# A convolution kernel's prologue: the first copy cut in two, a normalisation moved ahead of the second copy, and a load held back

## Chip, cores and metric

One core of a Trainium2 chip runs the kernel in one launch. The metric is the device time of one execution in microseconds (us), from runs of the whole kernel. Smaller is better. Engines are named as in the profile: PE is TensorE, DVE is VectorE, ACT is ScalarE, POOL is GpSimd and SP is SyncE; "PEq" or "SPq" is an engine's queue.

## What is computed

Each of 32 images of 32 channels (56 x 56, f32) is normalised per channel, convolved with a 7 x 7 kernel, and added to itself:

```python
def _gn(v, G=32, eps=1e-05):            # G equals the channel count
    m = jnp.mean(g, axis=(2, 3, 4), keepdims=True)
    s = jnp.var(g, axis=(2, 3, 4), keepdims=True)
    return ((g - m) / jnp.sqrt(s + eps)).reshape(v.shape)
...
kern = construct_kernel(weight, P)      # 9 weighted points per channel pair, spread bilinearly over 7 x 7
out = jax.lax.conv_general_dilated(x, kern, window_strides=STRIDE, padding=[(3, 3), (3, 3)], ...)
x = x + (out + bias[None, :, None, None])
```

## The kernel before

The work goes in 16 units of two images. The 128 partitions hold 4 groups of 32 channels; each group has every fourth row of the image, so a group has 14 rows. The convolution is done as nine streams (numbers 0 to 8): a stream is one combination of the even and odd columns and rows of the image or of their differences, and each takes 24 matmuls (`convolve`). A stream is held as two halves of 16 bits, a high one written by ACT (`high`) and a low one written by DVE (`low`), both in the tile xs. `BATCHES` says which streams one instruction makes: (0), (1, 2), (3), (4, 5), (6), (7, 8).

Half of a stream's matmuls read xs, the other half read xb, a copy of xs with the partition groups moved. POOL issues that copy as DMAs, three streams at a time, four DMAs (`shift(u, par, b)` for streams 3b to 3b+2); the semaphore shifted[par][b] counts their landing, and PE waits for it at streams 0, 3 and 6 of a unit.

What precedes the streams of a unit u, in order: SP loads x into xraw (a ring of four units); ACT sums it (`sums`), PE folds the sum over the groups (`mean` on PE), DVE writes negmean (`mean` on DVE); ACT sums the squares (`squares`), PE folds them (`variance`), DVE writes var (`spread`), ACT a root (`root`), DVE four small steps (`newton_step`) that end with scale and offset. Then the unit is normalised into xn: ACT does partitions 0 to 95 (`normalise`, L358), POOL partitions 96 to 127 (`normalise`, L794). DVE takes the differences e and d of xn (L489), then ACT and DVE make the streams.

After the matmuls, ACT adds the bias to stream 0's result (`middle`, tile m, L378), DVE combines the banks (`outs_0` to `outs_4`, L536), and SP stores the result. PE may not start stream 3 of a unit before `middle` of that unit is done.

The order on every engine is written out by hand; engines meet through semaphores alone. Each engine takes its own list in order, so an instruction that waits holds all behind it. Units 0 and 1 have lists of their own, since the 7 x 7 filter is made at the same time: `filter_sum`, `filter_high` (ACT, L428) and `filter_low` (DVE, L686), five of each, of which stream s needs those up to FILTER_OF[s]. PE runs matmuls on zeros (`warm`) where it would stand idle there. From unit 2 on, loops repeat one pattern.

Of the kernel before, what the change touches and what calls it, by code (L numbers as in the profile page):

```python
# [8 lines left out]
ROWS = SIDE // GROUPS  # L9
PER = 2  # L10
UNITS = BATCH // PER
# [5 lines left out]
SLOTS = ROWS + 1  # L17
# [14 lines left out]
NS = len(STREAMS)  # L32
# [14 lines left out]
def build(nc, x, weight, P, bias, out):  # L47
# [8 lines left out]
    with ctx:  # L56
# [6 lines left out]
        def sem(name):  # L63
            return ctx.enter_context(nc.semaphore(name))
# [92 lines left out]
        zeros_built = sem("zeros_built")  # L157
        xn_zeroed = sem("xn_zeroed")
        ends_zeroed = sem("ends_zeroed")
        hats = sem("hats")  # L160
        diag_ready = sem("diag_ready")
        cols_ready = sem("cols_ready")
# [122 lines left out]
        @block.sync  # L285
        def _(sp):
            def load(u, r, groups=range(GROUPS)):
                for m in range(PER):
                    for g in groups:
                        fetch(sp, u, r, m, g)  # L290

            def store(u, par):
                sp.wait_ge(combined, OUTS * u + OUTS)
                for m in range(PER):
                    for g in range(GROUPS):
                        put(sp, u, par, m, g)

            load(0, 0, (0, 1))
            load(1, 1)
            sp.dma_start(biascol[:, :], bias.rearrange("(a c b) -> a c b", a=1, b=1)  # L300
                         .broadcast_to([GROUPS, CH, 1])).then_inc(bias_loaded, DMA)
            load(2, 2)
            load(3, 3)
            with sp.Fori(0, UNITS // RING - 1) as it:
                for h in range(RING):
                    u = it * RING + h
                    sp.wait_ge(seeded, 2 * u + 2)
                    sp.wait_ge(last_group_normalised, NORMS * u + NORMS)
                    load(u + RING, h)
                    store(u, h % 2)  # L310
            for u in range(UNITS - RING, UNITS - 1):
                store(u, u % 2)
            last_store(sp, 0)
            sp.wait_ge(stored[0], LOAD * (UNITS // 2))
            sp.wait_ge(stored[1], LOAD * (UNITS // 2 + 1))

        @block.scalar
        def _(act):
# [109 lines left out]
                act.activation(flat(w[:, 0, dst]), flat(src), ACT.Copy).then_inc(whi_ready, 1)  # L428

            high(0, 0, *BATCHES[0], first=True)  # L430
            high(0, 0, *BATCHES[1], first=True)
            squares(1, 1)
            filter_high(0)
            filter_high(1)
            seed(0, 0, 0, first=True)
            high(0, 0, *BATCHES[2], first=True)
# [2 lines left out]
            filter_high(2)  # L439
            high(0, 0, *BATCHES[4], first=True)  # L440
            filter_high(3)
            high(0, 0, *BATCHES[5], first=True)
            normalise(1, 1, first=True)
            act.wait_ge(bias_loaded, DMA)
            middle(0, first=True)
            high(1, 1, *BATCHES[0], first=True)
# [28 lines left out]
        def _(dve):  # L475
# [224 lines left out]
            low(0, 0, *BATCHES[0])  # L700
            filter_sum(1, sums4[:, 2:4], kern[:, 0:2], kern[:, 2:4])
            low(0, 0, *BATCHES[1])
            differences(0, 0)
            filter_low(0)
            spread(1)
            second_differences(0, 0)
            newton_step(1, 1)
# [9 lines left out]
            differences(1, 1)  # L717
            outs_0(0)
            low(1, 1, *BATCHES[0])
            mean(2, 0)  # L720
            low(1, 1, *BATCHES[1])
            filter_low(4)
            outs_1(0)
            second_differences(1, 0)
            spread(2)
# [17 lines left out]
        @block.gpsimd  # L743
        def _(pool):
            for t in range(2):
                pool.dma_start(pts[:, t, :], P[t:t + 1].rearrange("t c (a k) -> (t c a) k", a=CHUNKS)
                               ).then_inc(points_loaded, DMA)
            pool.dma_start(wnat[:, :], weight.rearrange("o c k -> o (c k)")).then_inc(weights_loaded, DMA)
            pool.memset(ident[:, :], 0.0).then_inc(ident_built, 1)
            pool.wait_ge(ident_built, 1)  # L750
            pool.affine_select(out=ident[:, :], in_=ident[:, :], compare_op=ALU.not_equal, fill=1.0,
                               base=0, pattern=[[-1, CH]], channel_multiplier=1).then_inc(ident_built, 1)
            for n in range(8):
                j, q = n // 2, n % 2
                pool.memset(offs[:, 16 + n:17 + n], -float(4 * q + j)).then_inc(offs_built, 1)
            pool.memset(own[:, :], 0.0).then_inc(own_built, 1)
            for n in range(CHUNKS):
                pool.wait_ge(own_built, n + 1)
                pool.affine_select(out=own[:, :], in_=own[:, :], compare_op=ALU.not_equal, fill=1.0,
                                   base=-n, pattern=[[-CHUNKS, CH]], channel_multiplier=1).then_inc(own_built, 1)  # L760
            pool.memset(eye[:, :], 0.0).then_inc(eye_built, 1)
            for n, k in enumerate(range(1 - GROUPS, GROUPS)):
                cut = eye[:, 32 * max(k, 0):128 + 32 * min(k, 0)]
                pool.wait_ge(eye_built, n + 1)
                pool.affine_select(out=cut, in_=cut, compare_op=ALU.not_equal, fill=1.0, base=32 * min(k, 0),
                                   pattern=[[-1, 128 - 32 * abs(k)]], channel_multiplier=1).then_inc(eye_built, 1)
            for b in range(THIRDS):
                pool.memset(xb[:, :, 3 * b + 2, 1, SLOTS - 1], 0.0).then_inc(ends_zeroed, 1)

            def shift(u, par, b):  # L770

                pool.wait_ge(hi_ready, NS * u + 3 * b + 3)
                pool.wait_ge(lo_ready, NS * u + 3 * b + 3)
                line = QS * PER
                run = 3 * 2 * SLOTS * line
                src = xs[:, par, 3 * b:3 * b + 3].rearrange("p s a n q m -> p (s a n q m)")
                dst = xb[:, par, 3 * b:3 * b + 3].rearrange("p s a n q m -> p (s a n q m)")
                for g in (0, 2, 1, 3):

                    past, k = divmod(WINDOW[g] + 2, GROUPS)  # L780
                    f = WINDOW.index(k)
                    pool.dma_start(dst[32 * g:32 * g + 32, 0:run - line * past],  # L782
                                   src[32 * f:32 * f + 32, line * past:run]).then_inc(shifted[par][b], DMA)

            def normalise(u):

                pool.wait_ge(newton, NEWTON * (u + 1))
                if u > 1:

                    pool.wait_ge(differenced, DIFFS * (u - 1))  # L790
                    pool.wait_ge(hi_ready, NS * (u - 1))
                    pool.wait_ge(lo_ready, NS * (u - 1))
                for m in range(PER):
                    pool.tensor_scalar(normalised_part(96, 128, u % 2, m),  # L794
                                       image(u % RING, m)[96:128, :].rearrange("p (n w k) -> p k n w", n=ROWS, k=2),
                                       scale[96:128, m:m + 1], offset[96:128, m:m + 1], ALU.mult, ALU.add
                                       ).then_inc(last_group_normalised, 1)

            pool.wait_ge(ends_zeroed, THIRDS)
            pool.wait_ge(xn_zeroed, 6)  # L800
            normalise(0)
            for u in range(UNITS):
                shift(u, u % 2, 0)
                shift(u, u % 2, 1)
                if u + 1 < UNITS:
                    normalise(u + 1)
                shift(u, u % 2, 2)

        @block.tensor
        def _(pe):  # L810
# [65 lines left out]
                for n in range(count):  # L876
                    pe.matmul(ps_s[:, 0:N], zeros[:, 0:128], zeros[:, 0:N], start=True, stop=True)

            warm(12)
            variance(1)  # L880
            warm(8)

            def convolve(u, par, s, nth, first_row=0, end=ROWS, into=None):
                i, j = STREAMS[s]
                pe.wait_ge(whi_ready, FILTER_OF[s])
                pe.wait_ge(lo_ready, NS * u + s + 1)
# [3 lines left out]
                for c, (n, q, t) in enumerate(order):  # L890
                    if n == 2 and order[c - 1][0] == 1:
                        pe.wait_ge(wlo_ready, FILTER_OF[s])
                    wide = min(QW, width(s) - q)
                    for p, xs_or_xb in ((HALF, xs), (0, xb)):
                        if c == 0 and p == 0 and s % 3 == 0:
                            pe.wait_ge(shifted[par][s // 3], SHIFTS * (nth + 1))
                        moving = xs_or_xb[:, par, s, n % 2, t + first_row:t + end, q:q + wide, :]
                        last = pe.matmul(into[p:p + HALF, :, 0:PER * wide], w[:, n // 2, s, q, t, :],  # L898
                                         moving.rearrange("p n q m -> p n (q m)"),
                                         start=fresh and c == 0, stop=c == len(order) - 1,  # L900
                                         skip_group_check=not fresh)
                last.then_inc(conv_done, 1)

            def step(u, par, nth, stats, first=False, last=False):
                for s in range(NS):
# [20 lines left out]
                    if s == 7:  # L926
                        pe.wait_ge(seeded, 2 * u + 2)
                    if not last or s < 6:
                        convolve(u, par, s, nth)
                if last:  # L930
                    for h, (a, b) in enumerate(PARTS):
                        for s in range(6, NS):
# [31 lines left out]
```

## Time and profile before

| what | value |
|---|---|
| median of 3 runs | 309.94 us (307.97 to 313.49) |
| the profiled execution | 310.6 us, of which 308.8 us are its span, first to last instruction |
| PE busy | 291.3 us, 94% of the span |
| DVE, ACT, POOL busy | 84%, 67%, 46% of the span |
| mean granted TensorE clock | 0.982 of full speed |
| moved by DMA | 59.10 MB |

Times in the rows below count from the start of the span. "Busy" rows of PE overlap, since matmuls are pipelined; the spacing of their starts is what one costs. An entry in square brackets is idle time of the engine ahead of that row, and what ended it.

### The profile page before, as it was taken

To read this page: it belongs to the slowest core of one execution; us is meant where nothing else is said; L and a number is where in the kernel's file an instruction comes from. 1 tells how busy PE (TensorE), PEld (TensorE's weight loads), DVE (VectorE), ACT (ScalarE), POOL (GpSimd) and SP (SyncE) were. 2 spreads that over 40 slices of the span, in tenths; PEclk is the share of its full clock that TensorE was granted. 3 is DMA by queue.
4 is the path that set the end of the run, shared out by engine and by line. 5 is a ranking of instruction groups with operands and counts; after the bars stand their busy time and mean duration, and the time that the engine had idled before them with its cause. 6 is when DMAs were issued, how large, how long until landed. Compare 5 with 4: busy or idle time off the path is not lost.

```text
span 308.8 us, 9928 instructions
## 1 busy us (share of the span) xinstructions
PE 291.3 (94%) x3527; PEld 198.9 (64%) x3527; DVE 259.9 (84%) x426; ACT 208.0 (67%) x328; POOL 142.8 (46%) x256
## 2 busy tenths in 40 slices
PE   6955997999999999999999999999999999999991
PEld 3733675666666666666666666666666666666681
DVE  4599688989899898989898989989898989897241
ACT  3687676869687695959686968769595968470300
POOL 6134628273645455372828364545546282825000
PEclk9897999999999999999999999999999999999997
DMA  8968735699999999999999999999999986769605
GB/s 143 152 128 201 174 91 139 155 217 210 232 207 229 242 207 229 213 233 221 211 216 226 221 216 214 210 223 236 224 209 232 204 196 164 174 164 232 150 2 107
DMA packets 128383, 59.10 MB, mean 191 GB/s; under 512 B 122196, under 2 KB 122196, under 8 KB 128356
## 3 DMA queue, kind: packets, MB, share of 16 engines
q1 hardware_dynamic: 115268, 24.90, 45.1%
q0 software_dynamic: 9312, 33.04, 41.2%
q10 hardware_dynamic: 3776, 0.80, 1.4%
q8 instruction: 15, 0.25, 0.4%
q14 instruction: 12, 0.10, 0.1%
HBM read 12.88 MB, written 12.85 MB: 83 GB/s over the span
## 4 chain that ended last, share of the span: by engine, by line
PE 89%; DVE 3%; DMA 2%; POOL 2%; issue 2%; ACT 0%; DVEq 0%; POOLq 0%; ACTq 0%
PE ps_eo L898 29%; PE ps_x L898 21%; PE ps_s L898 21%; PE ps_y L898 14%; DMA xb<-xs 1%; DMA wnat<-L_conv_weight 1%; PE ps_eo L862 1%; POOL xb L782 1%; DVE xs L532 1%; PE ps_x L862 1%; DVE e L489 1%; PE ps_stat L828 1%; POOL xn L794 1%; PE ps_x L845 1%; DVE sums L681 0%
## 5 line engine op out<-in xcount | busy, mean ns | idle before, releaser
L782 POOL DMA_DIRECT2D xb<-xs x192 | 93.7, 494 | 132.1 <-DVE xs L532 126.2
L898 PE MATMUL ps_eo<-xs,w 128*64 128x392 f16 (+2 forms) x576 | 98.2, 323 | 0.1
L898 PE MATMUL ps_eo<-xb,w 128*64 128x392 f16 (+2 forms) x576 | 98.0, 323 | 0.0
L898 PEld LDWEIGHTS ps_eo<-xs,w 128*64 128x64 f16 x576 | 61.6, 109 | 26.7 <-DVE part L536 0.4
L898 PE MATMUL ps_s<-xb,w 128*64 128x392 f16 (+2 forms) x396 | 70.6, 328 | 3.2 <-DMA xb<-xs 3.2
L898 PE MATMUL ps_s<-xs,w 128*64 128x392 f16 (+2 forms) x396 | 70.7, 328 | 1.8 <-ACT m L378 1.8
L898 PE MATMUL ps_x<-xb,w 128*64 128x392 f16 (+1 forms) x402 | 69.2, 324 | 0.0
L898 PE MATMUL ps_x<-xs,w 128*64 128x392 f16 (+1 forms) x402 | 69.1, 324 | 0.0
L898 PEld LDWEIGHTS ps_eo<-xb,w 128*64 128x64 f16 x576 | 61.5, 109 | 1.8
L898 PEld LDWEIGHTS ps_s<-xs,w 128*64 128x64 f16 x396 | 43.2, 110 | 21.3 <-ACT m L378 2.2
L372 ACT ACTIVATE xs<-e 128x900 f16<-128x900 f32 x48 | 45.9, 956 | 13.2 <-DVE e L489 11.5
L898 PEld LDWEIGHTS ps_x<-xs,w 128*64 128x64 f16 x402 | 42.1, 109 | 18.3
L532 DVE TENSOR_TENSOR xs<-e,xs 128x900 f16<-128x900 f32 x48 | 52.3, 1090 | 0.0
L898 PE MATMUL ps_y<-xb,w 128*64 128x392 f16 (+1 forms) x288 | 49.2, 324 | 0.0
L898 PE MATMUL ps_y<-xs,w 128*64 128x392 f16 (+1 forms) x288 | 49.2, 324 | 0.0
L794 POOL TENSOR_SCALAR xn<-xraw,scale,offset 32x784 f32<-32x784 f32 x32 | 44.5, 1401 | 7.3 <-DVE offset L528 6.7
L898 PEld LDWEIGHTS ps_s<-xb,w 128*64 128x64 f16 x396 | 43.3, 111 | 5.0 <-DMA xb<-xs 3.5
L898 PEld LDWEIGHTS ps_x<-xb,w 128*64 128x64 f16 x402 | 42.1, 109 | 1.1
L898 PEld LDWEIGHTS ps_y<-xs,w 128*64 128x64 f16 x288 | 31.0, 109 | 13.6
L342 ACT ACTIVATE junk<-xraw,negmean 128x784 f16<-128x784 f32 x32 | 30.1, 941 | 12.3 <-DVE negmean L480 12.3
L358 ACT ACTIVATE xn<-xraw,offset,scale 96x784 f32<-96x784 f32 x32 | 34.9, 1146 | 1.6 <-DVE offset L528 1.5
L489 DVE TENSOR_TENSOR e<-xn 128x900 f32<-128x900 f32 x16 | 17.5, 1096 | 19.3 <-POOL xn L794 19.3
(100 smaller groups left out, 416.2 us busy)
## 6 DMA issues: line engine op xcount, KB each, us to landing
xb<-xs POOLq DMA_DIRECT2D x96, 168.8 KB, 3.8
xb<-xs POOLq DMA_DIRECT2D x96, 166.9 KB, 3.7
xraw<-x SPq DMA_DIRECT2D x124, 98.0 KB, 4.5
out<-result SPq DMA_DIRECT2D x120, 98.0 KB, 3.9
xraw<-x ACTq DMA_DIRECT2D x4, 98.0 KB, 4.1
out<-result SPq DMA_DIRECT2D x4, 56.0 KB, 2.3
out<-result ACTq DMA_DIRECT2D x4, 56.0 KB, 2.4
out<-result SPq DMA_DIRECT2D x4, 42.0 KB, 2.5
```

Source lines behind the costliest of these rows:

```text
L342: last = act.activation(junk[:, r % 2, m, :], image(r, m), ACT.Square, bias=negmean[:, r % 2, m:m + 1], accum_out=ssq[:, m:m + 1])
L358: act.activation(normalised_part(0, 96, r % 2, m), image(r, m)[0:96, :].rearrange("p (n w k) -> p k n w", n=ROWS, k=2), ACT.Identity, bias ...
L372: act.activation(halves(par, 0, s, count), stream(s, par), ACT.Copy).then_inc(hi_ready, count)
L489: dve.tensor_tensor(o, x0, x1, ALU.subtract).then_inc(differenced, 1)
L532: dve.tensor_tensor(halves(par, 1, s, count), stream(s, par), halves(par, 0, s, count), ALU.subtract).then_inc(lo_ready, count)
L782: pool.dma_start(dst[32 * g:32 * g + 32, 0:run - line * past], src[32 * f:32 * f + 32, line * past:run]).then_inc(shifted[par][b], DMA)
L794: pool.tensor_scalar(normalised_part(96, 128, u % 2, m), image(u % RING, m)[96:128, :].rearrange("p (n w k) -> p k n w", n=ROWS, k=2), sca ...
L828: last = pe.matmul(ps_stat[p:p + HALF, a:b], eye[:, p:p + HALF], moments[:, a:b], start=True, stop=True)
L845: pe.matmul(ps_x[:, n % 2, 0:N], zeros[:, 0:128], zeros[:, 0:N], start=True, stop=True)
L862: last = pe.matmul((ps_eo, ps_x)[n // 2][:, n % 2, 0:256], diag[:, k, 4 * n:4 * n + 4, :].rearrange("p g c -> p (g c)"), cols[:, k].rearra ...
L898: last = pe.matmul(into[p:p + HALF, :, 0:PER * wide], w[:, n // 2, s, q, t, :], moving.rearrange("p n q m -> p n (q m)"), start=fresh and ...
```

## The change

**POOL.** Unit 0's copy of streams 0 to 2 (four DMAs) becomes a copy of stream 0 alone (four, counted by a new semaphore first_stream_shifted) and one of streams 1 and 2 (four more, counted by shifted[0][0]). POOL's normalisation of unit 1 now stands behind those eight DMAs, ahead of the copy of streams 3 to 5; before, it stood behind that. One memset of the last row of stream 0's xb is new.

**PE.** Stream 0 of unit 0 waits for first_stream_shifted, stream 1 for shifted[0][0]. The zero matmuls ahead of `variance(1)` are 26 instead of 12, those behind it 6 instead of 8.

**ACT.** filter_high(0) comes ahead of the high half of streams 1 and 2; the normalisation of unit 1 comes ahead of the high half of streams 7 and 8 of unit 0.

**DVE.** filter_low(0) comes ahead of `differences(0, 0)`; unit 2's negmean comes behind unit 1's low half of streams 1 and 2 and filter_low(4).

**SP.** Ahead of the load of unit 3 it waits until shifted[0][0] is complete.

```diff
@@ SP
             load(2, 2)
+            sp.wait_ge(shifted[0][0], SHIFTS)
             load(3, 3)
@@ ACT
             high(0, 0, *BATCHES[0], first=True)
+            filter_high(0)
             high(0, 0, *BATCHES[1], first=True)
             squares(1, 1)
-            filter_high(0)
             filter_high(1)
...
             filter_high(3)
+            normalise(1, 1, first=True)
             high(0, 0, *BATCHES[5], first=True)
-            normalise(1, 1, first=True)
             act.wait_ge(bias_loaded, DMA)
             middle(0, first=True)
@@ DVE
             low(0, 0, *BATCHES[1])
+            filter_low(0)
             differences(0, 0)
-            filter_low(0)
             spread(1)
...
             low(1, 1, *BATCHES[0])
-            mean(2, 0)
             low(1, 1, *BATCHES[1])
             filter_low(4)
+            mean(2, 0)
             outs_1(0)
@@ POOL
+            pool.memset(xb[:, 0, 0, 1, SLOTS - 1], 0.0).then_inc(ends_zeroed, 1)
             def shift(u, par, b):
-
-                pool.wait_ge(hi_ready, NS * u + 3 * b + 3)
-                pool.wait_ge(lo_ready, NS * u + 3 * b + 3)
+                shift_streams(u, par, 3 * b, 3, shifted[par][b])
+
+            def shift_streams(u, par, s, count, done):
+
+                pool.wait_ge(hi_ready, NS * u + s + count)
+                pool.wait_ge(lo_ready, NS * u + s + count)
                 line = QS * PER
-                run = 3 * 2 * SLOTS * line
+                run = count * 2 * SLOTS * line
...
                     pool.dma_start(dst[32 * g:32 * g + 32, 0:run - line * past],
-                                   src[32 * f:32 * f + 32, line * past:run]).then_inc(shifted[par][b], DMA)
+                                   src[32 * f:32 * f + 32, line * past:run]).then_inc(done, DMA)
...
             normalise(0)
-            for u in range(UNITS):
+            shift_streams(0, 0, 0, 1, first_stream_shifted)
+            shift_streams(0, 0, 1, 2, shifted[0][0])
+            normalise(1)
+            shift(0, 0, 1)
+            shift(0, 0, 2)
+            for u in range(1, UNITS):
                 shift(u, u % 2, 0)
                 shift(u, u % 2, 1)
                 if u + 1 < UNITS:
                     normalise(u + 1)
@@ PE
-            warm(12)
+            warm(26)
             variance(1)
-            warm(8)
+            warm(6)
...
-                        if c == 0 and p == 0 and s % 3 == 0:
+                        if c == 0 and p == 0 and first and s == 0:
+                            pe.wait_ge(first_stream_shifted, SHIFTS)
+                        elif c == 0 and p == 0 and (s == 1 if first and s < 3 else s % 3 == 0):
                             pe.wait_ge(shifted[par][s // 3], SHIFTS * (nth + 1))
```

On POOL, before, from the normalisation of unit 0 on (L794 is a normalisation of one unit, L782 a DMA of a copy, with the elements of one partition):

```order
L794 TENSOR_SCALAR xn<-xraw,scale,offset 32x2x14x28 x2
L782 DMA xb<-xs 32x2670
L782 DMA xb<-xs 32x2700 x2
L782 DMA xb<-xs 32x2670 x2
L782 DMA xb<-xs 32x2700 x2
L782 DMA xb<-xs 32x2670
L794 TENSOR_SCALAR xn<-xraw,scale,offset 32x2x14x28 x2
L782 DMA xb<-xs 32x2670
```

In the changed kernel the same place reads so (L800 is the normalisation, L788 a copy's DMA):

```order
L800 TENSOR_SCALAR xn<-xraw,scale,offset 32x2x14x28 x2
L788 DMA xb<-xs 32x870
L788 DMA xb<-xs 32x900 x2
L788 DMA xb<-xs 32x870
L788 DMA xb<-xs 32x1770
L788 DMA xb<-xs 32x1800 x2
L788 DMA xb<-xs 32x1770
L800 TENSOR_SCALAR xn<-xraw,scale,offset 32x2x14x28 x2
L788 DMA xb<-xs 32x2670
L788 DMA xb<-xs 32x2700 x2
```

The first copy is eight small DMAs instead of four, and the second normalisation now stands between them and the copy of streams 3 to 5, the first row of four DMAs of 2670 and 2700 elements.

On ACT, before, from filter_high(2) to the first half of unit 1's stream 0 (L428 filter_high, L372 a high half, L358 the normalisation, L378 `middle`):

```order
L428 ACTIVATE w<-sums 128x2x256
L372 ACTIVATE xs<-d 128x450
L428 ACTIVATE w<-kern 128x512
L372 ACTIVATE xs<-e 128x2x450
L358 ACTIVATE xn<-xraw,offset,scale 96x2x14x28 x2
L378 ACTIVATE m<-ps_s,biascol,scales 128x392
L372 ACTIVATE xs<-xn 128x450
```

And in the changed kernel (L430, L374, L360 and L380):

```order
L430 ACTIVATE w<-sums 128x2x256
L374 ACTIVATE xs<-d 128x450
L430 ACTIVATE w<-kern 128x512
L360 ACTIVATE xn<-xraw,offset,scale 96x2x14x28 x2
L374 ACTIVATE xs<-e 128x2x450
L380 ACTIVATE m<-ps_s,biascol,scales 128x392
L374 ACTIVATE xs<-xn 128x450
```

The normalisation of unit 1 has gone ahead of the high half of streams 7 and 8, the only row here that writes xs from e.

## Rows read from the trace of the kernel before

**Rows 1.** Waits of PE over the whole span: us in total, times, longest:

```profile
PE ps_s L898 <- DMA xb<-xs: 3.2, 1, 3.2
PE ps_stat L828 <- ACT junk L342: 2.7, 1, 2.7
PE ps_s L898 <- ACT m L378: 1.8, 1, 1.8
```

**Rows 2.** Stretches: length, busy us of each engine, granted clock, DMA share, GB/s:

```profile
16.00:24.00 8.00, 4.70 (x32) 2.38 (x30) 7.88 (x13) 7.07 (x12) 2.93 (x6) 1.00 0.67 136
24.00:27.60 3.60, 0.39 (x4) 0.14 (x4) 3.50 (x8) 3.15 (x6) 0.24 (x1) 1.00 0.82 211
27.60:31.10 3.50, 3.50 (x24) 2.18 (x26) 3.50 (x6) 2.20 (x3) 2.69 (x5) 0.52 0.85 194
```

**Rows 3.** The chain that ended last, in order of time: start, us, what:

```profile
27.57 3.56 PE ps_s L898 x17
31.13 3.99 PE ps_eo L898 x42
...
43.39 0.16 DVE var L486
...
54.34 2.18 PE ps_s L898 x24
...
67.50 3.94 PE ps_eo L898 x48
```

**Rows 4.** PE in order of time: start, us, line, tile written and read:

```profile
17.54 2.15 PE L877 MATMUL ps_s<-zeros 128*128 128x392 f16 x12
...
35.11 0.33 PE L898 MATMUL ps_s<-xb,w 128*64 128x392 f16 x1
```

**Rows 5.** POOL in order of time:

```profile
15.05 2.12 POOL L794 TENSOR_SCALAR xn<-xraw,scale,offset 32x784 f32<-32x784 f32 x2 [6.74 <-DVE offset L528]
...
28.37 1.93 POOL L782 DMA_DIRECT2D xb<-xs  x4 [4.13 <-DVE xs L532]
30.34 3.27 POOL L794 TENSOR_SCALAR xn<-xraw,scale,offset 32x784 f32<-32x784 f32 x2
33.54 1.99 POOL L782 DMA_DIRECT2D xb<-xs  x4
```

**Rows 6.** POOL again, the first instruction of that second normalisation alone:

```profile
30.34 2.19 POOL L794 TENSOR_SCALAR xn<-xraw,scale,offset 32x784 f32<-32x784 f32 x1
```

**Rows 7.** DVE in order of time:

```profile
19.31 0.62 DVE L532 TENSOR_TENSOR xs<-xn,xs 128x450 f16<-128x450 f32 x1
...
25.49 0.16 DVE L528 TENSOR_TENSOR offset<-scale,negmean 128x2 f32<-128x2 f32 x1
...
26.71 1.09 DVE L532 TENSOR_TENSOR xs<-e,xs 128x900 f16<-128x900 f32 x1
...
29.86 0.69 DVE L686 TENSOR_TENSOR w<-kern,w 128x512 f16<-128x512 f32 x1
30.46 1.10 DVE L532 TENSOR_TENSOR xs<-e,xs 128x900 f16<-128x900 f32 x1
```

**Rows 8.** ACT in order of time:

```profile
19.49 0.95 ACT L372 ACTIVATE xs<-e 128x900 f16<-128x900 f32 x1 [0.90 <-DVE e L489]
...
26.96 0.61 ACT L428 ACTIVATE w<-kern 128x512 f16<-128x512 f32 x1
...
29.76 2.18 ACT L358 ACTIVATE xn<-xraw,offset,scale 96x784 f32<-96x784 f32 x2
...
45.53 0.85 ACT L334 ACTIVATE junk<-xraw 128x784 f16<-128x784 f32 x1
```

**Rows 9.** Issue to landing of the four copy DMAs issued from 28.37 on:

```profile
DMA to landing us min/median/max: 3.3/4.4/5.0
```

**Rows 10.** Issue to landing of the four copy DMAs issued from 33.54 on:

```profile
DMA to landing us min/median/max: 2.6/3.0/3.2
```

**Rows 11.** SP's x loads from 24 on: shortest, median, longest issue, first and last start:

```profile
L186 SPq DMA_DIRECT2D xraw<-x x8: 563/571/612, 24.2 to 29.6; - x8
```

More of the change, by code:

```diff
@@ L159, in build @@
         ends_zeroed = sem("ends_zeroed")
+        first_stream_shifted = sem("first_stream_shifted")
         hats = sem("hats")
@@ L768, in _ @@
                 pool.memset(xb[:, :, 3 * b + 2, 1, SLOTS - 1], 0.0).then_inc(ends_zeroed, 1)
+            pool.memset(xb[:, 0, 0, 1, SLOTS - 1], 0.0).then_inc(ends_zeroed, 1)
             def shift(u, par, b):
-                pool.wait_ge(hi_ready, NS * u + 3 * b + 3)
-                pool.wait_ge(lo_ready, NS * u + 3 * b + 3)
+                shift_streams(u, par, 3 * b, 3, shifted[par][b])
+            def shift_streams(u, par, s, count, done):
+                pool.wait_ge(hi_ready, NS * u + s + count)
+                pool.wait_ge(lo_ready, NS * u + s + count)
                 line = QS * PER
-                run = 3 * 2 * SLOTS * line
-                src = xs[:, par, 3 * b:3 * b + 3].rearrange("p s a n q m -> p (s a n q m)")
-                dst = xb[:, par, 3 * b:3 * b + 3].rearrange("p s a n q m -> p (s a n q m)")
+                run = count * 2 * SLOTS * line
+                src = xs[:, par, s:s + count].rearrange("p s a n q m -> p (s a n q m)")
+                dst = xb[:, par, s:s + count].rearrange("p s a n q m -> p (s a n q m)")
                 for g in (0, 2, 1, 3):
@@ L797, in normalise @@
                                        ).then_inc(last_group_normalised, 1)
-            pool.wait_ge(ends_zeroed, THIRDS)
+            pool.wait_ge(ends_zeroed, THIRDS + 1)
             pool.wait_ge(xn_zeroed, 6)
             normalise(0)
-            for u in range(UNITS):
+            shift_streams(0, 0, 0, 1, first_stream_shifted)
[4 more added lines that the diff above has]
+            for u in range(1, UNITS):
                 shift(u, u % 2, 0)
@@ L877, in warm, with convolve @@
                     pe.matmul(ps_s[:, 0:N], zeros[:, 0:128], zeros[:, 0:N], start=True, stop=True)
-            warm(12)
+            warm(26)
             variance(1)
-            warm(8)
-            def convolve(u, par, s, nth, first_row=0, end=ROWS, into=None):
+            warm(6)
+            def convolve(u, par, s, nth, first_row=0, end=ROWS, into=None, first=False):
                 i, j = STREAMS[s]
@@ L928, in step @@
                     if not last or s < 6:
-                        convolve(u, par, s, nth)
+                        convolve(u, par, s, nth, first=first)
                 if last:
```

## The prediction

> **What bounds the kernel now.** I read the waits of PE first, then granted clock by stretches, then the chain in order of time. PE is busy 94% of the span, and its list of waits has few entries [rows 1]: 2.7 us for ACT's squares of unit 1, 3.2 us for the first copy of xs into xb, 1.8 us for `middle` of unit 1, all in the first 55 us. From 54.34 us on PE runs into the end without a wait, one unit after the other, with 48 matmuls in 3.94 us, so 1.97 us a stream [rows 3]. So the prologue alone can change the time, and what counts is by how much PE's start at 54.34 us moves; every unit behind it moves along.
>
> The wait of 3.2 us costs more than itself. In the 3.6 us around it PE works 0.39 us; then the granted clock is 0.52, about the lower level of 1.2 GHz, for most of the next 3.5 us [rows 2]. Streams 0, 1 and 2 of unit 0 take 3.56 + 3.99 = 7.55 us there [rows 3]; at the rate of the later units they take 1.5 x 3.94 = 5.91 us. The slow clock costs 1.64 us. After the wait of 2.7 us, in the stretch from 16 to 24 us, the clock stayed at 1.00 [rows 2].
>
> So wait and slow clock together are 4.8 us, which the change aims at. What stands next behind them decides: PE's first xb matmul of stream 3 ran at 35.11 us [rows 4]. It needs the copy of streams 3 to 5, whose four DMAs went out from 28.37 us in 1.93 us, the last at about 29.8 [rows 5], with 5.0 us as the longest from issue to landing [rows 9]: landed at 34.8. PE was 0.3 us later than that. Whatever is won ahead of stream 3, PE can start stream 3 only 0.3 us earlier, unless this copy moves too.
>
> **The change part by part.** *First copy split.* Stream 0's low half ends at 19.93 [rows 7]. A copy's first issue comes 0.57 us behind the low half that it waits for (26.71 + 1.09 = 27.80, then 28.37 [rows 5, 7]), so the small copy goes out from 20.5, its last DMA at 22.0, and with 2.6 to 3.2 us to landing [rows 10] PE starts stream 0 at 24.6 to 25.2 instead of 27.57. The second four follow at 22.5 to 24.4 and land by 27.1, or by 28.9 with the 5.0 us of rows 9. Streams 1 and 2 then end at 31.1 to 32.9, while before stream 3 began at about 35. This gains 2 to 4 us up to stream 3. The four more issues cost POOL 1.9 us in time in which it waited for DVE.
>
> *Unit 1 normalised ahead of the second copy.* This is the term that decides. POOL has scale and offset at 25.65 [rows 7] and starts at about 25.9 (15.05 was also 0.24 us behind its offset). Its two instructions took 2.12 us for unit 0, but 3.27 us for unit 1 [rows 5]. The longer one is the first: started at 30.34, it took 2.19 us instead of 1.06 [rows 6], and ended 0.97 us after DVE's low half, which ran from 30.46 to 31.56 [rows 7]. It had been there since 30.34, while DVE was still in filter_low(3) (29.86 to 30.55), and yet did not come in between the two; it ran when DVE stopped. In the changed kernel POOL arrives at 25.9, and DVE works without a gap until the low half of streams 7 and 8 ends: it was busy 3.50 us of the 3.60 up to 27.6, and all of the next 3.50 [rows 2], with seven more tensor-tensor instructions on SBUF tiles in that time. So I expect the normalisation to be held there from 25.9 to about 31.6 and then to take 2.1 us, as before.
>
> The Trainium skill ("SBUF — State Buffer", section "Who interferes with whom") says the same: a DVE instruction with two SBUF inputs contends with a GpSimd instruction that reads SBUF, the pair of ports is locked for a whole instruction, and issue order decides who blocks. It speaks against this change; the 2.19 us agree with it, though its "issue order" leaves two outcomes at a boundary between DVE instructions, and the second is the first rival below.
>
> *When the copy of streams 3 to 5 lands.* It now stands behind the normalisation. ACT's own normalisation now comes at about 27.5 (behind the row of 26.96), takes 2.18 us, and the high half of streams 7 and 8 behind it 0.95, to about 30.5 [rows 8]; so DVE's last low half starts at 30.51 rather than 30.46. All moves by 0.05: POOL's first DMA of the copy goes out at 33.6 (before, the DMA behind the normalisation went out at 33.54 [rows 5]), its last at 35.05. The landing is bounded by two rows: 3.2 us where few loads were in flight [rows 10], 5.0 where SP was issuing eight x loads over the same time [rows 9, 11]. I take 5.0: unit 3's load is released at about 27, takes 8 x 0.6 us, and unit 4's eight loads follow at once, 5.4 us from first to last issue [rows 11], so until about 38. The copy lands at 40.05 (38.25 at the other end): 4.95 us after 35.11.
>
> *The clock behind it.* PE waits from 31 or 33 to 40, longer than the 3.2 us that brought the clock down before, so stream 3 starts at the lower level. I take the price of before, 1.64 us, with 0.8 to 2.5 as bounds (half and one and a half times it), as nothing fixes when the clock returns.
>
> *SP's wait.* Behind it on SP stand unit 3's and unit 4's loads and the first store. Unit 3's x is summed at 45.53 [rows 8]; issued from 27, it lands by about 35. Ten microseconds cover it, and the wait itself costs nothing. Its effect on the copy is counted above.
>
> *The small moves.* filter_high(0) fits into ACT's 0.90 us of idle time [rows 8]. filter_low(0) and `differences` only change places, and their sum is the same. The 26 zero matmuls cost 2.15 / 12 = 0.18 us each, 4.7 us from 17.54 [rows 4], to 22.2; PE waited until 17.54 + 2.15 + 2.67 = 22.36. Nothing. Unit 2's negmean goes behind two DVE instructions that took 1.1 and 0.7 us in such shapes; PE's fold of that mean now comes so late that DVE is done with them. Nothing, and at most 1 us if PE were early; ACT's squares then have less time ahead of PE's `variance(2)`.
>
> *What follows stream 3.* From DVE's var of unit 2 (43.39) to PE's start at 54.34 [rows 3] lies a chain over DVE, POOL, DVE and ACT of 10.95 us, unchanged in its order. It begins with PE's own `variance(2)` ahead of stream 7, so the 1.8 us wait stays and moves along with PE.
>
> *Sum.* 4.95 + 1.64 = 6.6 us later. The profiled execution took 310.6 us, 1.8 beyond its span; so 317.2. The median of the runs is 0.66 us below that: 316.5 us. Its own range: landing 1.8 us less to 0.4 more (one load took longer than the copies), clock -0.8 to +0.9: 313.9 to 317.8.
>
> **Rivals.** *POOL gets in at a DVE boundary.* If the port goes to whoever waits when an instruction ends, POOL runs at 26.3 to 28.4 and DVE is pushed back 2.1 us: the low half of streams 4 and 5 ends at 29.9, the copy goes out 30.5 to 31.9 and lands at 36.9, 1.8 us later than PE's old start, plus 1.64: 313.4 us. For it: one boundary seen is little, and POOL's request may have come too late for that one. Against it: POOL was there 0.2 us ahead of the end.
>
> *No hindrance.* POOL is done at 28.0, the copy goes out at 28.37 as before and lands at 34.8 with loads in flight. PE then waits 2 to 4 us instead of working slowly, and starts stream 3 0.3 us earlier, with the clock up or down behind it: 309.6 or 311.3 us. Against it stands the 2.19 us.
>
> *The other side: faster.* If POOL is not hindered and the copy also lands in the 3.2 us of rows 10, which needs that unit 3's load does not get in its way, it is there at 33.0, 2.1 us ahead of 35.11; PE's wait is then about 2 us, less than the 2.7 after which the clock stayed: 307.8 us. The point at which it turns is a landing at 35.1 with the clock up. No more can be won, since the low half of streams 4 and 5 still ends at 27.80: 2% is out of reach.
>
> **How the numbers follow.** The likeliest case 0.6, POOL at a boundary 0.18, no hindrance 0.13, faster 0.09. The range takes in the likeliest case, the boundary case and half of no hindrance: 310.7 to 318.0. A measurement of this kernel tells about 2% from no change, 6.2 us, which is 316.1. The likeliest case straddles it, so about 0.6 of its chance is slower by more, 0.37; faster by more than 2% has 0.02 left, and the rest is within.
>
> **What would show it.** Right: POOL's normalisation of unit 1 starts near 25.9 and ends near 33.6; PE runs streams 0 to 2 from about 25 at full clock, then waits some 8 us for the copy at stream 3; the clock is near 0.5 behind that; the 1.8 us wait for `middle` is still there. Wrong: POOL's two instructions end before 29 us, or the copy of streams 3 to 5 is issued before 31 us, or PE waits less than 3 us at stream 3.

## The result and the profile after

The changed kernel is slower: 313.89 us median (313.30 to 319.48, 4 runs) against 310.25 for the kernel before in the same comparison, a ratio of 1.0142 with a 95% interval of 1.0083 to 1.0202. A second measurement of the same kernel, the first experiment below, gave 314.16 us and 1.0113 (1.0076 to 1.0150). Some executions of these kernels are slower as a whole, among them the first profiled one of the changed kernel (319.48 us) and the profiled one with only the normalisation moved (315.24): ratios leave such executions out and medians do not, so kernels are best compared by their ratios, and the profile shown here is that of the second measurement (315.04 us, span 313.2).

Unit 0's mean came at 9.61 us in this execution and at 11.01 in the 319.48 us one, with the same code, against 10.94 before. The granted clock from 7 to 11 us was 1.00, 0.72 and 0.57 in the three, over the same instructions of PE. The early start lies ahead of all that the change moves. Yet all nine profiled executions below 315.1 us with the changed orders have it (offset of unit 1 at 24.5 to 24.7 us), and the two with the old orders do not (25.65 and 25.72), so no run here settles whether it comes with the change. Places are therefore compared from the end of DVE's offset of unit 1, at 25.65 us before and 24.52 here.

The waits of PE in the changed kernel (us in total, times, longest), answering to [rows 1]:

```profile
PE ps_s L911 <- DMA xb<-xs: 6.4, 1, 6.4
PE ps_s L911 <- ACT m L380: 2.5, 2, 1.8
...
PE ps_stat L839 <- ACT junk L344: 0.5, 1, 0.5
```

The 2.7 us for the squares has shrunk to 0.5. The wait of 3.2 us for the first copy is gone (0.5 us is left for its second part, ahead of stream 1), and a new wait of 6.4 us stands in its line. PE in order of time shows that it is stream 3's, and that stream 0 now starts early, answering to [rows 4]:

```profile
22.67 0.35 PE L911 MATMUL ps_s<-xb,w 128*64 128x392 f16 x1
...
30.09 0.35 PE L911 MATMUL ps_s<-xs,w 128*64 128x392 f16 x1 [0.69 <-ACT m L380]
36.89 0.54 PE L911 MATMUL ps_s<-xb,w 128*64 128x392 f16 x1 [6.45 <-DMA xb<-xs]
```

By stretches (length, busy us of PE, PEld, DVE, ACT and POOL, granted clock, DMA share, GB/s), answering to [rows 2]:

```profile
24.00:30.00 6.00, 4.89 (x57) 2.98 (x53) 5.93 (x10) 6.00 (x8) 5.38 (x2) 1.00 0.49 103
30.00:36.80 6.80, 0.35 (x1) 0.11 (x1) 6.80 (x7) 3.79 (x8) 4.22 (x9) 0.68 0.97 218
36.80:43.80 7.00, 6.91 (x52) 3.99 (x53) 1.11 (x2) 0.00 (x0) 1.93 (x4) 0.57 1.16 218
```

Streams 0 to 2 run at the full clock; PE then works 0.35 us of 6.8, and streams 3 and 4 run at 0.57. The chain that ended last (start, us, what) has the same places in it, answering to [rows 3]:

```profile
24.35 0.17 DVE offset L530
...
24.62 2.09 POOL xn L800
...
27.47 2.89 POOL xn L800
...
31.80 5.04 DMA xb<-xs
...
36.89 4.13 PE ps_s L911 x19
41.02 2.75 PE ps_x L911 x19
...
58.99 2.19 PE ps_s L911 x24
```

It passes through POOL's normalisation of unit 1 and the copy behind it. PE starts unit 1's stream 3 at 58.99 instead of 54.34: 4.65 us later, against 4.44 us between the times of the two profiled executions (315.04 and 310.60). The 4.65 us are three terms. Stream 3 of unit 0 starts 12.37 us behind the offset (36.89 - 24.52) instead of 9.46 (35.11 - 25.65): +2.91. Streams 3 and 4 take 6.87 us up to 43.76; before, they took 3.99 (PE's two sections of 2.15 and 1.84 us from 35.12): +2.88. The early start of this execution takes 1.13 back.

POOL, answering to [rows 5], and its two instructions one by one, answering to [rows 6]:

```profile
24.62 5.74 POOL L800 TENSOR_SCALAR xn<-xraw,scale,offset 32x784 f32<-32x784 f32 x2 [1.33 <-DVE offset L530]
30.30 4.08 POOL L788 DMA_DIRECT2D xb<-xs  x8
...
24.62 2.88 POOL L800 TENSOR_SCALAR xn<-xraw,scale,offset 32x784 f32<-32x784 f32 x1 [1.33 <-DVE offset L530]
...
27.47 2.89 POOL L800 TENSOR_SCALAR xn<-xraw,scale,offset 32x784 f32<-32x784 f32 x1
```

DVE over the same time, answering to [rows 7]:

```profile
24.43 0.68 DVE L688 TENSOR_TENSOR w<-sums,w 128x512 f16<-128x512 f32 x1
25.03 0.62 DVE L534 TENSOR_TENSOR xs<-d,xs 128x450 f16<-128x450 f32 x1
25.57 1.09 DVE L534 TENSOR_TENSOR xs<-e,xs 128x900 f16<-128x900 f32 x1
26.57 1.85 DVE L491 TENSOR_TENSOR e<-d 128x900 f32<-128x900 f32 x1
28.34 0.62 DVE L534 TENSOR_TENSOR xs<-d,xs 128x450 f16<-128x450 f32 x1
28.88 0.68 DVE L688 TENSOR_TENSOR w<-sums,w 128x512 f16<-128x512 f32 x1
29.48 1.38 DVE L688 TENSOR_TENSOR w<-kern,w 128x512 f16<-128x512 f32 x1
30.79 1.08 DVE L534 TENSOR_TENSOR xs<-e,xs 128x900 f16<-128x900 f32 x1
```

Each POOL instruction takes 2.88 us instead of 1.06, and in each of the two stretches just one DVE instruction is long: 1.85 us where the shape takes 1.09, and 1.38 where it takes 0.68. So POOL waits some 1.8 us and lets two boundaries between DVE instructions pass (near 25.1 and 25.65, then near 28.4 and 28.95); at the third it comes in, and DVE is the one that is held, 0.76 and 0.70 us. As the waits are equally long, the rows do not tell whether it is the third boundary or the 1.8 us that lets POOL in.

The landings of the copies (us from issue to landing, shortest, median, longest): first stream 0's four DMAs, then the four of streams 3 to 5, answering to [rows 9]:

```profile
DMA to landing us min/median/max: 1.8/1.8/1.9
...
DMA to landing us min/median/max: 3.2/4.1/5.0
```

### The profile page after: what moved, and what is told of

The parts are those of the page before. It is cut to its first block, busy times and chain, and to the rows that moved or that the text cites. A ratio compares the mean times of both kernels' runs of the same rounds, so it can differ in the third digit from the quotient of the medians.

```text
span 317.7 us, 9958 instructions
## 1 busy us (share of the span) xinstructions
PE 300.4 (95%) x3539; PEld 203.5 (64%) x3539; DVE 261.4 (82%) x426; ACT 208.2 (66%) x328; POOL 147.3 (46%) x261
## 4 chain that ended last, share of the span: by engine, by line
PE 88%; POOL 4%; DMA 3%; DVE 2%; issue 1%; ACT 0%; DVEq 0%; POOLq 0%; ACTq 0%
PE ps_eo L911 27%; PE ps_x L911 21%; PE ps_s L911 19%; PE ps_y L911 14%; POOL xn L800 2%; PE ps_s L888 2%; PE ps_x L873 2%; PE ps_eo L873 2%; DMA xb<-xs 2%; DMA wnat<-L_conv_weight 1%; DVE e L491 1%; POOL xb L788 1%; PE ps_stat L839 1%; DVE xs L534 0%; POOL pts L748 0%
## 5 line engine op out<-in xcount | busy, mean ns | idle before, releaser
L788 POOL DMA_DIRECT2D xb<-xs x196 | 95.7, 494 | 133.6 <-DVE xs L534 121.3
L374 ACT ACTIVATE xs<-e 128x900 f16<-128x900 f32 x48 | 45.6, 950 | 11.4 <-DVE e L491 9.7
L800 POOL TENSOR_SCALAR xn<-xraw,scale,offset 32x784 f32<-32x784 f32 x32 | 46.7, 1471 | 10.8 <-DVE offset L530 10.3
L360 ACT ACTIVATE xn<-xraw,offset,scale 96x784 f32<-96x784 f32 x32 | 34.8, 1144 | 1.6 <-DVE offset L530 1.5
L491 DVE TENSOR_TENSOR e<-d 128x900 f32<-128x900 f32 x32 | 34.4, 1110 | 0.0
```

The costliest lines, as they stand in the source:

```text
L360: act.activation(normalised_part(0, 96, r % 2, m), image(r, m)[0:96, :].rearrange("p (n w k) -> p k n w", n=ROWS, k=2), ACT.Identity, bias ...
L374: act.activation(halves(par, 0, s, count), stream(s, par), ACT.Copy).then_inc(hi_ready, count)
L491: dve.tensor_tensor(o, x0, x1, ALU.subtract).then_inc(differenced, 1)
L800: pool.tensor_scalar(normalised_part(96, 128, u % 2, m), image(u % RING, m)[96:128, :].rearrange("p (n w k) -> p k n w", n=ROWS, k=2), sca ...
```

## The experiments

Ratios are to the kernel before, measured beside it, with 95% intervals. *Changed* is the changed kernel.

**The same kernel again.** No edit.

> The changed kernel once more, for an execution whose prologue can be laid beside that of the kernel before. Theory (port): POOL's two instructions of unit 1's normalisation take about 5.7 us together instead of 3.3, the copy of streams 3 to 5 goes out about 5.7 us behind DVE's offset of unit 1 instead of 2.7, PE waits 6 us at stream 3; the time is 1.0 to 1.6% above the kernel before. Rival (loads): the normalisation is done about 2.5 us behind the offset and the copy takes over 5 us to land.

Measured: 314.16 us, 1.0113 (1.0076 to 1.0150); its profile is the one above. The slowdown is real, and POOL's stretch of 5.74 us fits neither the prediction, by which it is held until DVE stops, nor its first rival, by which it comes in at the first boundary.

**Normalisation of unit 1 put back** (*norm back* below). On *changed*:

```diff
-            normalise(1)
             shift(0, 0, 1)
+            normalise(1)
             shift(0, 0, 2)
```

> The changed kernel with POOL's normalisation of unit 1 put back behind the copy of streams 3 to 5; everything else of the change stays. Theory (port): the copy goes out 2.7 us behind the offset again, lands about 5 us after its last issue and PE starts stream 3 about where the kernel before does; the loss of 1.4% goes, 309.6 to 311.3 us, a ratio of 0.997 to 1.004 to the kernel before. Rival (loads): the held load of unit 3 is what makes the copy late, and the ratio stays above 1.01.

Measured: 311.15 us, 1.0011 (0.9985 to 1.0036). The loss is gone with this one move. POOL (the last row is its first instruction alone), DVE and the chain of this kernel:

```profile
27.39 1.95 POOL L788 DMA_DIRECT2D xb<-xs  x4 [3.92 <-DVE xs L534]
29.38 3.04 POOL L800 TENSOR_SCALAR xn<-xraw,scale,offset 32x784 f32<-32x784 f32 x2
...
29.38 1.18 POOL L800 TENSOR_SCALAR xn<-xraw,scale,offset 32x784 f32<-32x784 f32 x1
```

```profile
28.93 0.68 DVE L688 TENSOR_TENSOR w<-kern,w 128x512 f16<-128x512 f32 x1
29.66 1.81 DVE L534 TENSOR_TENSOR xs<-e,xs 128x900 f16<-128x900 f32 x1
```

```profile
28.85 4.66 DMA xb<-xs
...
33.55 4.13 PE ps_s L911 x23
37.68 2.52 PE ps_x L911 x23
```

The copy goes out 2.72 us behind the offset, as before (27.39 - 24.67 here, 28.37 - 25.65 there). It still takes 4.66 us to land, and streams 3 and 4 run slowly (6.65 us), so what the early streams 0 to 2 win is lost again at stream 3.

POOL's first instruction took 1.18 us here, though DVE was at work when it came, as in [rows 6], where it took 2.19. The difference is in DVE's list: its low half of streams 7 and 8 started at 29.66, 0.05 us behind the end of filter_low(3), and not 0.1 us ahead of that end as in [rows 7]. POOL came in at this first boundary, and DVE's low half was the one held (1.81 us instead of 1.09). The five kernels below that build on this one have the same: a gap of 0.04 to 0.08 us there and a low half of 1.79 to 1.82 us.

**Without SyncE's wait.** On *changed*:

```diff
-            sp.wait_ge(shifted[0][0], SHIFTS)
             load(3, 3)
```

> The changed kernel without SP's wait ahead of unit 3's load; everything else stays. Theory (port): the copy of streams 3 to 5 still goes out late, and unit 4's load may be over by then, so it lands up to 1.7 us sooner after its issue; 312 to 314 us, a ratio of 1.006 to 1.014. Rival (loads): the ratio falls to 1.00 or below.

Measured: 312.90 us, 1.0093 (1.0051 to 1.0135). Landing of the copy of streams 3 to 5, then the chain:

```profile
DMA to landing us min/median/max: 2.5/2.9/3.1
```

```profile
31.81 3.15 DMA xb<-xs
...
35.00 4.13 PE ps_s L910 x23
39.13 2.45 PE ps_x L910 x24
```

POOL's normalisation takes 5.70 us here too, but SP's loads of units 3 and 4 have all been issued by 28.7 us, before the copy goes out, and it lands in 3.15 instead of 5.04 us. The held load costs 1.9 us of landing. The slow clock stays. In time this kernel can't be told from *changed*: 1.0093 and 1.0113 have intervals that overlap.

**Only the normalisation moved.** On the kernel before:

```diff
-            for u in range(UNITS):
+            shift(0, 0, 0)
+            normalise(1)
+            shift(0, 0, 1)
+            shift(0, 0, 2)
+            for u in range(1, UNITS):
...
```

> The kernel before with one thing changed: POOL normalises unit 1 ahead of the copy of streams 3 to 5. Theory (port): POOL's normalisation is stretched to about 5.7 us here too, the copy goes out 3 us later, and as nothing is gained at streams 0 to 2, PE waits about 3 us at stream 3: 312.5 to 314.5 us, a ratio of 1.008 to 1.015. Rival (loads): no later than the kernel before, a ratio of 0.997 to 1.003.

Measured: 311.58 us, 1.0040 (1.0002 to 1.0078), less than the 1.008 to 1.015 expected. Its offset ends at 30.39; POOL from there:

```profile
30.50 5.66 POOL L794 TENSOR_SCALAR xn<-xraw,scale,offset 32x784 f32<-32x784 f32 x2 [1.52 <-DVE offset L528]
36.10 2.00 POOL L782 DMA_DIRECT2D xb<-xs  x4
```

The hindrance comes with the normalisation alone: 5.66 us, and the copy goes out 5.7 us behind the offset instead of 2.7. But the copy lands in 3.4 us, with no load held into it, and PE comes to stream 3 10.62 us behind the offset, 1.16 later than before. Streams 3 and 4 took 4.02 us at the full clock: with the first copy whole, PE waits 3.7 us ahead of stream 0, and is so late at stream 3 that it waits only 0.6 there. So the price of the move alone is 1.16 us. In the changed kernel the landing beside the held load adds 1.7 us to it (5.04 instead of 3.36), and the early streams 0 to 2 turn the late copy into a long wait, behind which the clock costs 2.88.

**DVE kept away from the port.** On *changed*, DVE waits until POOL has normalised:

```diff
             newton_step(1, 1)
+            dve.wait_ge(last_group_normalised, 2 * NORMS)
             filter_low(1)
```

> The changed kernel in which DVE waits, ahead of filter_low(1), until POOL has normalised unit 1, so that POOL has the time for itself. Theory (port): each of POOL's two instructions takes 1.06 us again instead of 2.85, DVE's list slips by about 2.2 us there instead of 1.4, and the copy of streams 3 to 5 goes out about 5 us behind the offset of unit 1 instead of 5.7: half a microsecond to one better than the changed kernel, a ratio of 1.007 to 1.012 to the kernel before. Rival (POOL is slow there for a reason of its own, such as the DMAs it has just issued): the two instructions still take over 4 us together.

Measured: 313.79 us, 1.0106 (1.0049 to 1.0164). POOL, then DVE's first instruction behind it:

```profile
24.73 2.17 POOL L801 TENSOR_SCALAR xn<-xraw,scale,offset 32x784 f32<-32x784 f32 x2 [1.32 <-DVE offset L530]
```

```profile
26.94 0.69 DVE L688 TENSOR_TENSOR w<-sums,w 128x512 f16<-128x512 f32 x1 [2.31 <-POOL xn L801]
```

With DVE at rest the same two instructions take 2.17 us: the 5.74 are DVE's doing. Nothing is gained, since DVE's rest pushes its own low half back: the copy goes out 5.1 us behind the offset, and PE starts stream 3 at 36.37.

**The wait filled.** On *changed*, zero matmuls ahead of stream 3:

```diff
+                        if first:
+                            warm(34)
```

> The changed kernel with 34 more matmuls on zeros on PE ahead of stream 3 of unit 0, some 5.7 us of the wait there. Theory (port and clock): the copy lands no earlier, but the granted clock stays at 1.00 and streams 3 and 4 take 4.0 us instead of 6.9; the ratio falls by 0.008 to 0.010, to 1.002 to 1.006. Rival (the clock is no part of the loss): the same as the changed kernel, 1.011 to 1.014.

Measured: 312.62 us, 1.0025 (0.9982 to 1.0068). Stretch of the wait, then the chain:

```profile
30.30:36.60 6.30, 6.09 (x35) 3.35 (x35) 6.30 (x7) 3.77 (x7) 4.13 (x9) 1.00 0.96 231
```

```profile
36.62 2.18 PE ps_s L911 x23
38.80 1.84 PE ps_x L911 x24
```

The copy is about as late as in *changed* (PE starts at 36.62, 11.9 us behind the offset instead of 12.4), but streams 3 and 4 take 4.02 us instead of 6.87. The clock's price at this place is 2.85 us, and it is paid because PE idles, not because it is late. The ratio falls from 1.0113 to 1.0025, which is 2.7 us.

**Only the split.** On the kernel before, the eight DMAs and PE's two waits alone:

```diff
-            for u in range(UNITS):
+            shift_streams(0, 0, 0, 1, first_stream_shifted)
+            shift_streams(0, 0, 1, 2, shifted[0][0])
+            shift(0, 0, 1)
+            normalise(1)
+            shift(0, 0, 2)
+            for u in range(1, UNITS):
...
```

> The kernel before with the first copy split alone: four DMAs for stream 0, four for streams 1 and 2, PE waiting for each; loads, orders and zero matmuls as before. Theory (what stands next decides): streams 0 to 2 are done 2 to 3 us sooner, but the copy of streams 3 to 5 goes out and lands as before, so PE waits for it; within 0.4% of the kernel before, a ratio of 0.996 to 1.006, the upper end where the clock falls in that wait. Rival (the first copy is the bound): 1.5% faster, 0.985.

Measured: 310.46 us, 1.0007 (0.9970 to 1.0045). Its chain:

```profile
29.89 5.21 DMA xb<-xs
...
35.15 3.48 PE ps_s L910 x23
38.63 1.83 PE ps_x L910 x24
```

Stream 3 starts at 35.15, before at 35.11: the early start is worth nothing, because the next copy sets the place. The slow clock has only moved, from streams 0 to 2 to stream 3. There nothing hides it: streams 3 and 4 take 5.31 us instead of 3.99, and the profiled execution, 311.98 us, is 1.4 us longer than that of the kernel before. The ratio does not show these 1.4 us; its interval reaches from -0.9 to +1.4 us.

**The load held longer, with the normalisation back.** Two kernels, on *norm back*; the second also has eight zero matmuls ahead of stream 3:

```diff
-            sp.wait_ge(shifted[0][0], SHIFTS)
+            sp.wait_ge(shifted[0][1], SHIFTS)
             load(3, 3)
```

> POOL's normalisation of unit 1 behind the copy of streams 3 to 5, and SP holds unit 3's load until that copy has landed, not the one of streams 1 and 2. Theory (port and loads): the copy goes out 2.7 us behind the offset and lands within 3.2 us of its last issue instead of 4.7, PE waits about 1.5 us at stream 3, less than it takes for the clock to fall: 305.5 to 308 us, a ratio of 0.984 to 0.993. Rival (the loads do not matter once POOL is in time): 0.998 to 1.003, as with the normalisation put back alone.

> The kernel norm_back_hold_next with 8 more matmuls on zeros on PE ahead of stream 3 of unit 0, 1.3 us of the wait there. If the clock falls in norm_back_hold_next, this one is better by up to 1.6 us; if it does not, the two are the same within 0.2% (0.6 us), and both stand at 0.984 to 0.993.

Measured: 309.09 us, 0.9972 (0.9951 to 0.9993), and with the fill 310.70, 1.0011 (0.9975 to 1.0047). The gain expected, 0.984 to 0.993, did not come. The copy of streams 3 to 5 now lands in 3.3 us. The fill brings the clock to 1.00 and gives nothing: PE starts unit 1's stream 3 at 53.06 us without it and at 53.09 with it, since it then waits at stream 6, for a copy into which the released loads fall (PE with the fill, then that copy's landing):

```profile
39.90 0.35 PE L911 MATMUL ps_eo<-xb,w 128*64 128x392 f16 x1 [1.68 <-DMA xb<-xs]
```

```profile
DMA to landing us min/median/max: 3.7/4.5/6.1
```

**Unit 4's load held instead.** On *norm back*, unit 3's load goes out as before, and SP's loop from unit 4 on waits until unit 1's first copy has landed; the second kernel again with eight zero matmuls, the third with unit 2's negmean back in its old place too:

```diff
-            sp.wait_ge(shifted[0][0], SHIFTS)
             load(3, 3)
+            sp.wait_ge(shifted[1][0], SHIFTS)
```

> POOL's normalisation of unit 1 behind the copy of streams 3 to 5; unit 3's load goes out at once as in the kernel before, and SP holds unit 4's load until unit 1's copy of streams 0 to 2 has landed. Theory (loads): no x load is in flight while unit 0's copies are, so those of streams 3 to 5 and 6 to 8 land within 3.2 us of their last issue, and unit 1's first within 3.3 instead of 5.2; one to two microseconds better than norm_back_hold_next, a ratio of 0.989 to 0.995. Rival (nothing left in the loads): the same as norm_back_hold_next, 0.995 to 0.999.

> The kernel hold_unit4 with 8 more matmuls on zeros on PE ahead of stream 3 of unit 0. If the granted clock falls in hold_unit4's wait at stream 3, this one is better by 0.5 to 1.5 us; if not, the same within 0.2%. Taken with the loads out of the way it should be the fastest of all: a ratio of 0.986 to 0.994.

> The kernel hold_unit4_fill with unit 2's negmean on DVE back where the kernel before has it, ahead of unit 1's low half of streams 1 and 2. Theory (the moved negmean costs where nothing else is late): in hold_unit4_fill it came 2 us behind PE's fold of that mean, and PE then waited 0.5 us for ACT's squares ahead of variance(2); that wait goes, and the chain behind it moves with it: 0.5 us, 0.1 to 0.3% better, a ratio of 0.991 to 0.996. Rival (the move is free or helps): the same as hold_unit4_fill or worse, with DVE idle ahead of negmean as in the kernel before.

Measured: 309.19 us, 0.9978 (0.9948 to 1.0009); with the fill 307.80, 0.9954 (0.9924 to 0.9985); with the negmean back too 307.32, 0.9947 (0.9915 to 0.9980). With the fill, the landing of the copy of streams 3 to 5, a wait of PE's, and PE's start of unit 1's stream 3:

```profile
DMA to landing us min/median/max: 2.5/2.9/3.2
```

```profile
40.68 0.28 PE L839 MATMUL ps_stat<-moments,eye 128*64 128x2 f32 x4 [0.50 <-ACT junk L344]
```

```profile
51.94 2.18 PE ps_s L911 x24
```

And PE's start of unit 1's stream 3 with the negmean back:

```profile
51.56 2.19 PE ps_s L911 x24
```

The copy of streams 3 to 5 lands in 3.2 us, and the two behind it, in 4.1 and 3.2 us, also go out with no load beside them: unit 4's load is issued from 43.7 us on. It falls into unit 1's copy of streams 3 to 5, which then takes 5.1 us and makes PE wait for nothing. Without the fill, 0.9978 is less than the 0.989 to 0.995 expected. Two runs over 314 us aside, the runs of that kernel fall in two groups: five of 309.19 to 310.12 us with a mean granted clock of 0.988 or 0.989, and six of 307.70 to 309.04 with 0.995 to 0.998. With the fill, all eleven up to 309.28 us have 0.994 to 0.998. So the clock seems to fall in that wait in some executions and not in others, though no profile here shows both.

Unit 2's moved negmean now shows: 0.50 us at `variance(2)`, gone when it is put back, with PE 0.38 us earlier (0.51 from the offset). In time the two kernels can't be told apart. The last one has the lowest ratio of the study, 0.5% under the kernel before.

## Why the prediction was right and where it failed

The time, 313.89 us, lies in the range of 310.7 to 318.0 and on the forecast side, 2.6 us under 316.5. The range was wide enough for two rivals; of the likeliest case's own range, 313.9 to 317.8, the time is the lower end, and it is nearer to the 313.4 of the first rival, whose mechanism did not happen either. Both ratios, 1.0142 and 1.0113, lie within 2% of no change, the case to which the prediction left 0.61, though the first interval reaches 1.0202.

*That the copy of streams 3 to 5 decides* held: the split by itself moved PE's stream 3 by 0.04 us and the time by a ratio of 1.0007.

*The first copy* came earlier than forecast. Its DMAs landed in 1.8 to 1.9 us, not 2.6 to 3.2, and PE started stream 0 at 22.67 (23.80 with the early start of 1.13 us added), not at 24.6 to 25.2. As nothing depended on it, this changed nothing.

*The normalisation held by DVE* held as a mechanism: 2.17 us with DVE at rest, 5.66 to 5.74 in four kernels with DVE at work, and no loss when it is put back behind the copy. The step that failed is its length. The prediction read [rows 5] and [rows 6] as POOL being shut out until DVE stops, 7.7 us from 25.9 to 33.6. POOL came in at the third boundary, twice, and took 5.7; the rival's first boundary (2.1 us) was as wrong for this place. So the copy went out at 30.4 us, 31.5 with the early start added: by the prediction's own sign of being wrong, a copy issued before 31 us, this is a borderline case. The single case in [rows 6] could not tell the outcomes apart, as DVE stopped at the second boundary there. *Norm back* shows how little decides: with 0.05 us between two DVE instructions, POOL came in at the first boundary. The Trainium skill ("SBUF — State Buffer", section "Who interferes with whom") says that a DVE instruction with two SBUF inputs contends with a GpSimd instruction that reads SBUF, that the ports they share are an exclusive lock, and that issue order decides who blocks. The traces agree on the lock: while POOL has its turn, DVE's instruction takes 1.85 us instead of 1.09. They do not agree on the order between back-to-back DVE instructions, where POOL, which had come first, lost two boundaries before it won.

*The landing* was forecast at 5.0 us and took 5.04. That held loads cause it, counted but not shown in the prediction, the run without SP's wait shows: 3.15 us. With that, the term "copy later than PE's old start" was 4.95 us in the forecast and 2.91 measured, the difference being POOL's 2 us.

*The clock* was the second term mis-sized: 1.64 us, with 2.5 as its upper bound, against 2.88 measured here and 2.85 by the filled wait. The price taken from [rows 2, 3] was that of another place, where the clock came back within streams 0 to 2; here the granted clock was 0.57 over streams 3 and 4, near the lower level of 1.2 GHz for most of them. It was also the price of one execution, with a mean granted clock of 0.982; runs of the kernel before between 307.6 and 311.7 us had 0.977 to 0.994.

That the sum comes close is luck in part. The two errors nearly cancel: 4.95 + 1.64 = 6.6 forecast, 2.91 + 2.88 = 5.8 measured, of which this execution's early start hides 1.1. It was also 0.9 us above its kernel's median (315.04 against 314.16), which is why the medians differ by 3.7 us and not by 4.4. What those 0.9 us were isn't settled by these runs; its mean granted clock was 0.977, and 0.986 in the two runs at 313.67 and 313.78 us.

*SP's wait* cost nothing on SP, as forecast. *The small moves* were free in the changed kernel; the negmean's costs 0.5 us once PE is early, within the bound of 1 us. *The 1.8 us wait* for `middle` of unit 1 stayed, at 1.7 or 1.8 us in all kernels here but the one with the load held longer and the fill, where it was 1.1.

## What to carry to other kernels

When a wait is taken away, look for the next transfer that the same engine needs, and ask by how much that one is early: here it was 0.3 us, which is why the split alone gained nothing. An instruction of POOL that reads SBUF and is moved in front of POOL's DMA issues carries the time it loses to DVE's two-input instructions into those DMAs. A load is best released into a copy for which nothing waits: with the fill, unit 4's load held until then gave 0.9954, and unit 3's released one copy later only chose which copy was late (1.0011; the two intervals just overlap).

## What the runs showed of the hardware

- An instruction of POOL behind back-to-back DVE instructions with two SBUF inputs took 2.81 to 2.89 us instead of 1.06 to 1.10, coming in at the third boundary after some 1.8 us of waiting. Where DVE's next instruction started 0.04 to 0.08 us behind the end of the one before, POOL came in at the first boundary and took 1.13 to 1.19 us; DVE's instruction was then the one held, by 0.7 us.
- The copy of unit 0's streams 3 to 5, four DMAs, landed in 3.1 to 3.4 us with no x loads beside it and in 4.6 to 5.2 with them; a copy of streams 6 to 8 into which two held loads fell took 6.1, and one behind another copy with no load beside it 4.1.
- The length of a wait alone did not tell whether the clock fell. It stayed at 1.00 in the stretch with the wait of 2.7 us [rows 1, 2]; with the load held longer, it was 0.72 over 30 to 36 us, where PE waited 0.7 and 1.7 us with one matmul between. Eight zero matmuls ahead of that wait kept it at 1.00 over the same stretch.
